# A graph transformer layer on one core: K projected ahead of Q, key rows loaded earlier, fills issued by ScalarE, and the scratch of Q and K in runs of 256 tokens

### Which function is being tuned?

```python
xn = _layernorm(x)
# graph part: w[e] = dinv[src] * dinv[dst], self loops added; in the kernel a dense count matrix
h = agg(xn @ W1 + b1)
h = relu(gamma * (h - mu) * rsqrt(var + 1e-5) + beta)
h = agg(h @ W2 + b2)
# attention, 8 heads of 64
q, k, v = relu(xn @ Wq.T + bq), relu(xn @ Wk.T + bk), xn @ Wv.T + bv
attn = softmax(einsum('bhnd,bhmd->bhnm', q, k) / (k.sum(-1, keepdims=True) + 1e-6))
o = einsum('bhnm,bhmd->bhnd', attn, v) @ Wo.T + bo
x = x + h + o
x = x + experts(_layernorm(x))       # top 2 of 64, capacity 512
```

### What does the change do?

The K projections come first and the Q projections after them, so the key sums follow the first four projections. Two score steps stand inside the last Q projection, whose PSUM banks move out of their way. From the third load on, key rows are loaded two to three blocks ahead of their comparison, and the weights of K and Q are loaded at blocks 3 and 5. The six fills of the count copies are issued by ScalarE on semaphores of their own. The scratch of Q and K is laid out as [level, run, row, 256 tokens] instead of [level, row, 1280 tokens]; stores and stack loads follow it. The bias of V is no longer added to V, but to the divided attention output. The order of layer norm factors, weight splits and key comparisons on VectorE changes in the V stage. The third column range is divided ahead of the counts, and its sums are spread after the third column block of the output projection. The first eight scatters use two copies only.

```diff
-    q_dram = nc.dram_tensor("q_scratch", [2, D, TP], F32, kind="Internal").ap()
-    k_dram = nc.dram_tensor("k_scratch", [2, D, TP], F32, kind="Internal").ap()
+    q_dram = nc.dram_tensor("q_scratch", [2, TP // RUN, D, RUN], F32, kind="Internal").ap()
+    k_dram = nc.dram_tensor("k_scratch", [2, TP // RUN, D, RUN], F32, kind="Internal").ap()
...
         PARTS = [(0, 4), (4, NB)]
+        QK_BANK = [n % 4 for n in range(18)] + [4, 5, 7, 3, 4, 5]
         KEY_V = 8
         KEY_QK = [0, 1, 2, 2, 3, 4, 4, 5, 5]
+        KEY_LOAD = {1: 2, 2: 3, 4: 4, 5: 5, 6: 6, 7: 7, 8: 8, 9: 9}
         KEY_FULL = KEY_V + KEY_QK[-1]
         CL_SET = [0, 1, 2, 3, 4, 0, 1, 4, 0, 1]
         IDX_CHUNKS = [0, 1, 2, 4, 6, 8, 10, 12] + list(range(13, NKC + 1))
-        COPY_OF = [0, 1, 0, 1] + [(2, 0, 1)[c % 3] for c in range(EC - 4)]
+        COPY_OF = [0, 1] * 4 + [(2, 0, 1)[c % 3] for c in range(EC - 8)]
...
-            for r, w in enumerate((WqT, WkT)):
+            def load_weight(r, w):
                 sp.wait_ge(w_lo, r + 1)
                 sp.dma_start(WRAW[r][:, :, :], w_view(w)).then_inc(w_in[2 + r], 16)
+            def runs(t):
+                return t.rearrange("p (a t) -> p a t", t=RUN)
             def load_stack(h, slot, half):
                 rows = bass.ds(h * DH, DH)
                 part = slice(half * DH, (half + 1) * DH)
-                sp.dma_start(QS[slot][part, :, :].bitcast(F32),
-                             q_dram[:, rows, :].rearrange("l d t -> d l t")).then_inc(stack_in[slot], 16)
-                sp.dma_start(KS[slot][part, :].bitcast(F32), k_dram[half, rows, :]).then_inc(stack_in[slot], 16)
+                for l in range(2):
+                    sp.dma_start(runs(QS[slot][part, l, :].bitcast(F32)),
+                                 q_dram[l, :, rows, :].rearrange("a d t -> d a t")).then_inc(stack_in[slot], 16)
+                sp.dma_start(runs(KS[slot][part, :].bitcast(F32)),
+                             k_dram[half, :, rows, :].rearrange("a d t -> d a t")).then_inc(stack_in[slot], 16)
...
                 sp.dma_start(v_dram[:, :, blk(b)], VV[:, :, b, :].bitcast(F32)).then_inc(v_out, 16)
-                if b >= 2:
-                    load_keys(b)
-            for j in range(2 * NPAIR):
-                sp.wait_ge(qk_lo, NT * (j + 1))
-                pr, d = j % NPAIR, (q_dram if j < NPAIR else k_dram)
-                sp.dma_start(d[0, blk(pr), :], QH[j % 2][:, :].bitcast(F32)).then_inc(qk_out[j % 2], 16)
-                sp.dma_start(d[1, blk(pr), :], QL[j % 2][:, :].bitcast(F32)).then_inc(qk_out[j % 2], 16)
-                for n in range(KEY_V + KEY_QK[j] + 2, min(KEY_V + KEY_QK[j + 1] + 2, KEY_FULL)):
-                    load_keys(n)
-                if j == NPAIR + 1:
-                    sp.wait_ge(v_out, 16 * NB)
-                    sp.wait_ge(qk_out[0], 32 * (NPAIR // 2 + 1))
-                    load_stack(0, 0, 0)
-                    load_stack(0, 0, 1)
-                    load_values(0, 0)
-            sp.wait_ge(qk_out[0], 32 * NPAIR)
-            sp.wait_ge(qk_out[1], 32 * NPAIR)
+                if b in KEY_LOAD:
+                    load_keys(KEY_LOAD[b])
+                if b == 3:
+                    load_weight(0, WkT)
+                if b == 5:
+                    load_weight(1, WqT)
             def load_half(n):
                 if n >= 2:
                     sp.wait_ge(key_part, n - 1)
...
                 sp.dma_start(krow_half[n % 2][:, :],
                              row_bcast(key_flat[first_key:first_key + HALF * EP])).then_inc(krow_half_in[n % 2], 16)
+            for j in range(2 * NPAIR):
+                if j == 2 * NPAIR - 1:
+                    sp.wait_ge(key_cmp, KEY_FULL - 1)
+                    load_half(0)
+                    load_half(1)
+                if j == NPAIR + 1:
+                    sp.wait_ge(v_out, 16 * NB)
+                    sp.wait_ge(qk_out[0], 32 * (NPAIR // 2 + 1))
+                    load_stack(0, 0, 0)
+                    load_stack(0, 0, 1)
+                    load_values(0, 0)
+                sp.wait_ge(qk_lo, NT * (j + 1))
+                pr, d = j % NPAIR, (k_dram if j < NPAIR else q_dram)
+                for l, q in enumerate((QH, QL)):
+                    sp.dma_start(d[l, :, blk(pr), :].rearrange("a d t -> d a t"),
+                                 runs(q[j % 2][:, :].bitcast(F32))).then_inc(qk_out[j % 2], 16)
+                for n in range(KEY_V + KEY_QK[j] + 2, min(KEY_V + KEY_QK[j + 1] + 2, KEY_FULL)):
+                    load_keys(n)
+            sp.wait_ge(qk_out[0], 32 * NPAIR)
+            sp.wait_ge(qk_out[1], 32 * NPAIR)
             load_stack(1, 1, 0)
             sp.wait_ge(s_ready, 1)
             load_stack(1, 1, 1)
...
-            def fill(m):
...
-                if m >= 2:
-                    gp.wait_ge(fill_out[m % 2], 16 * (m // 2))
-                gp.dma_start(rows[:, k * n:(k + 1) * n, :],
...
             def scatter(c):
                 r = COPY_OF[c]
                 if c % KCOLS == 0 and c // KCOLS in IDX_CHUNKS:
                     gp.wait_ge(idx_ready, IDX_CHUNKS.index(c // KCOLS) + 1)
                 if r not in COPY_OF[:c]:
                     gp.wait_ge(dump_out, 16 * NCOPY)
-                    for m in range(2):
-                        gp.wait_ge(fill_out[m], 16 * (r + 1) * FILLS // 2)
+                    for m in range(r * FILLS, (r + 1) * FILLS):
+                        gp.wait_ge(fill_out[m], 16)
                 else:
                     gp.wait_ge(scat_done[r], 16 * COPY_OF[:c].count(r))
...
-            for m in range(5):
-                fill(m)
-            scatter(0)
-            fill(5)
-            for c in range(1, 64):
+            for c in range(64):
                 scatter(c)
...
             def v_high(b):
-                act.wait_ge(v_biased, b + 1)
-                nc.scalar.activation(VV[:, :, bass.ds(b, 1), 0:DH].rearrange("p h a d -> p (h a) d"),
-                                     vt[:, bass.ds(b % 2, 1), :].rearrange("p a (h d) -> p (a h) d", h=H),
+                act.wait_ge(v_ps, b + 1)
+                nc.scalar.activation(VV[:, :, b, 0:DH], PS[:, b % 2 + 2, :].rearrange("p (h d) -> p h d", h=H),
                                      ACT.Copy).then_inc(v_hi, 1)
...
+            def fill(m):
+                r, k = m // FILLS, m % FILLS
+                rows = c_dram[r][0:CSIZE, :].rearrange("(p c k) a -> p c (k a)", p=P, k=ZW)
+                n = CSIZE // (P * ZW * FILLS)
+                act.dma_start(rows[:, k * n:(k + 1) * n, :],
+                              zeros[:, None, :].to_broadcast([P, n, ZW])).then_inc(fill_out[m], 16)
             act.wait_ge(w_in[0], 16)
             weight_high(0)
+            xt_high(0)
             xt_high(1)
             act.wait_ge(w_in[1], 16)
             weight_high(1)
+            act.wait_ge(zeros_set, 1)
+            fill(0)
+            fill(1)
             x_norm(2)
             x_norm(3)
+            fill(2)
             for b in range(NB):
                 v_high(b)
                 if b + 2 < NB:
                     xt_high(b + 2)
-                if b < 3:
-                    x_norm(2 * b + 4)
-                    x_norm(2 * b + 5)
+                for n in ((4, 5), (6,), (7, 8), (9,))[b] if b < 4 else ():
+                    x_norm(n)
+                if b in (0, 2, 4):
+                    fill(3 + b // 2)
...
+            for j in range(2 * NPAIR):
+                pr = j % NPAIR
+                bias = (bk_sb if j < NPAIR else bq_sb)[:, pr:pr + 1]
+                if j >= 2:
+                    act.wait_ge(qk_out[j % 2], 32 * (j // 2))
+                if 2 <= j <= NPAIR:
+                    act.wait_ge(ks_read, j - 1)
+                if j == NPAIR + 1:
+                    act.wait_ge(ks_ps, 1)
+                for t, (c0, w) in enumerate(TILES):
+                    n = NT * j + t
+                    act.wait_ge(qk_ps, n + 1)
+                    nc.scalar.activation(QF[j % 2][:, c0:c0 + w], PS[:, QK_BANK[n], 0:w], ACT.Relu, bias=bias)
+                    nc.scalar.activation(QH[j % 2][:, c0:c0 + w], PS[:, QK_BANK[n], 0:w], ACT.Relu,
+                                         bias=bias).then_inc(qk_act, 1)
+                    if n == NT * (2 * NPAIR - 1):
+                        exp_step(0, 0)
...
-            def v_bias(b):
-                ve.wait_ge(v_ps, b + 1)
-                V.tensor_tensor(one(vt[:, bass.ds(b % 2, 1), :]), one(PS[:, bass.ds(b % 2 + 2, 1), :]), bv_all[:, :],
-                                ALU.add).then_inc(v_biased, 1)
...
+            ve.wait_ge(bias_in, 16)
+            for b in range(NB):
                 h1_bias(b)
                 if b == 1:
                     compare_keys(0)
                 v_low(b)
-                xt_low(b + 2)
+                if b + 2 < NB:
+                    xt_low(b + 2)
                 if b == 0:
-                    ln_factors(4, NB)
-                elif b > 1:
-                    compare_keys(b - 1)
```

(142 more changed lines are left out.)

75 lines of the change are left out of this document (22 added, 53 removed).

### Where does the old version spend its time?

One profiled execution on the slowest core, in us unless ns is written; L12 is line 12 of the kernel. 1 busy time (PEld: TensorE's weight loads), 2 busy tenths in 40 slices (PEclk: granted clock), 3 DMA queues, 4 the chain that ended last, 5 costly groups with the idle time before them and its releaser, 6 DMA issues.

```text
span 682.3 us, 10274 instructions
## 1 busy us (share of the span) xinstructions
PE 634.3 (93%) x3731; PEld 546.8 (80%) x3731; DVE 519.0 (76%) x1195; ACT 363.0 (53%) x597; POOL 373.4 (55%) x218
## 2 busy tenths in 40 slices
PE   2993989999899999999999999999899999899997
PEld 2772868887799998999899989977677888688874
DVE  5872875533799989998999899977990986565675
ACT  2240135432688898888889888973332044300450
POOL 2235887866587878787868688881327800000000
PEclk9997889988899999999999999998899999899999
DMA  9898868888766473738273821117581000200004
GB/s 297 328 388 251 185 154 244 228 219 230 160 127 123 67 122 65 124 46 142 41 136 32 146 24 2 2 2 279 207 277 58 1 1 5 65 0 1 1 0 150
DMA packets 104230, 84.10 MB, mean 123 GB/s; under 512 B 70461, under 2 KB 83023, under 8 KB 104182
## 3 DMA queue, kind: packets, MB, share of 16 engines
q1 hardware_dynamic: 34834, 72.54, 36.4%
q0 software_dynamic: 68672, 10.23, 13.4%
q10 hardware_dynamic: 676, 0.69, 0.4%
HBM read 54.85 MB, written 28.24 MB: 122 GB/s over the span
## 4 chain that ended last, share of the span: by engine, by line
PE 75%; DVE 14%; DMA 4%; issue 3%; ACT 2%; SPq 1%; DVEq 0%; ACTq 0%
PE PS L1302 14%; PE PS L1377 13%; PE PS L1403 12%; PE PS L1390 12%; PE PS L1569 6%; PE PS L1497 3%; PE PS L1454 3%; PE PS L1533 3%; PE PS L1619 2%; DMA wraw<-in_L_gnn_W_dram 2%; DMA krow<-key_scratch 2%; DVE sn L973 2%; PE PS L1342 1%; DVE pt1l L981 1%; DVE key_eq L867 1%
## 5 line engine op out<-in xcount | busy, mean ns | idle before, releaser
L525 POOL DMA_INDIRECT count_scratch<-key_val,key_idx x160 | 322.9, 2018 | 90.9 <-DMA count_scratch<-key_val,key_idx 50.2
L973 DVE TENSOR_SCALAR_CACHE_REDUCE sn<-PS,negr 128x1250 f32<-128x1250 f32 x80 | 121.4, 1518 | 19.3 <-PE PS L1377 18.3
L636 ACT ACTIVATE pr<-sn,negmax 128x1250 f32<-128x1250 f32 x80 | 106.7, 1334 | 9.9 <-DVE sn L973 9.5
L1377 PE MATMUL PS<-ks,qs 128*128 128x512 f32 (+1 forms) x480 | 107.9, 361 | 3.9 <-DVE sn L973 3.8
L1390 PE MATMUL PS<-ident,pr 128*128 128x128 f32 x800 | 104.1, 275 | 2.4 <-ACT pr L636 1.7
L1390 PEld LDWEIGHTS PS<-ident,pr 128*128 128x128 f32 x800 | 89.7, 141 | 9.9 <-ACT pr L636 2.5
L1377 PEld LDWEIGHTS PS<-ks,qs 128*128 128x128 f32 x480 | 80.6, 194 | 16.3 <-DVE sn L973 5.3
L646 ACT ACTIVATE pt1h<-PS 128x512 fp32r<-128x512 f32 x80 | 55.0, 701 | 19.6 <-PE PS L1390 19.2
L981 DVE TENSOR_TENSOR pt1l<-PS,pt1h 128x512 fp32r<-128x512 f32 x80 | 62.2, 815 | 2.1 <-ACT pt1h L646 2.0
L646 ACT ACTIVATE pt0h<-PS 128x512 fp32r<-128x512 f32 x80 | 55.3, 702 | 15.7 <-PE PS L1390 14.9
L981 DVE TENSOR_TENSOR pt0l<-PS,pt0h 128x512 fp32r<-128x512 f32 x80 | 62.0, 815 | 0.2 <-ACT pt0h L646 0.2
(11 more groups left out here) (212 smaller groups left out, 1336.5 us busy)
## 6 DMA issues: line engine op xcount, KB each, us to landing
qs<-q_scratch SPq DMA_DIRECT2D x16, 640.0 KB, 6.2
count_scratch<-zeros POOLq DMA_DIRECT2D x6, 1600.0 KB, 12.8
cl<-count_scratch SPq DMA_DIRECT2D x30, 320.0 KB, 5.2
krow<-key_scratch SPq DMA_DIRECT2D x13, 500.0 KB, 6.2
v_scratch<-VV SPq DMA_DIRECT2D x10, 512.0 KB, 5.2
ks<-k_scratch SPq DMA_DIRECT2D x16, 320.0 KB, 7.0
vs<-v_scratch SPq DMA_DIRECT2D x8, 640.0 KB, 4.0
krow_half<-key_scratch SPq DMA_DIRECT2D x14, 250.0 KB, 3.4
```

The source lines that it names most:

```text
L525: nc.gpsimd.indirect_dma_start(out=c_dram[r], out_offset=bass.IndirectOffsetOnAxis(ap=key_idx[0:EP, c:c + 1], axis=0), in_=key_val[0:EP, c ...
L636: nc.scalar.activation(PR[i % 2][:, 0:T], SN[i % 2][:, :], ACT.Exp, scale=-1.0, bias=negmax[:, i % 2:i % 2 + 1], accum_out=rowsum[:, bass. ...
L973: V.tensor_scalar(SN[i % 2][:, :], ps_flat[:, 0:T], negr[:, bass.ds(g, 1)], None, ALU.mult, ALU.min, accum_out=negmax[:, i % 2:i % 2 + 1]) ...
L1377: last = MM(PS[:, t, 0:w], QS[s][:, part, blk(i % NB)], KS[s][:, c0:c0 + w], start=part == 0, stop=part == 1)
```

### How fast was the old version?

| | before |
|---|---|
| median of 3 runs | 683.86 us (682.11 to 686.09) |
| time of the profiled execution | 684.15 us |
| its span | 682.3 us |
| TensorE matmuls busy | 634.3 us (93%) |
| VectorE busy | 519.0 us (76%) |
| ScalarE busy | 363.0 us (53%) |
| GpSimd busy | 373.4 us (55%) |
| mean granted TensorE clock | 0.964 |
| DMA packets, bytes | 104,230, 84.10 MB |
| packets under 2 KB | 83,023 |

### What was expected?

TensorE, busy for 93% of the span, was taken to bound the kernel, so only its waits and lower-clock stretches could be won: 684 - 9 - 7 - 5 + 1 = 664 us, with a range of 654 to 676 us.

### Faster or slower?

The kernel now needs 1.3% less time.

The changed kernel took 674.38 us (median of 4 runs, 673.46 to 675.61), against 683.44 us before (4 runs, 682.11 to 686.09). The ratio is 0.9872, with a 95% interval of 0.9839 to 0.9905: 1.3% faster, some 9 us. The profiled execution has a span of 671.4 us against 682.3 us, 10.9 us less. The profiled execution is the fastest of the four, so its gain is a little larger than that of the medians. The range held the time, but the gain is less than half of the 20 us forecast.

What follows compares the result with a forecast made beforehand.

Steps and rivals of the forecast that it cites:

- The V stage: Value and H1 stage: of some 13 us of wait and 2.7 us of lower clock, 9 us won.
- The way into attention: After the last key sums: two score steps inside last Q projection, key sums four projections earlier, 7 us won.
- about 1 us: Cost of 1 KB instead of 5 KB runs in scratch traffic and of key sums spread among K projections.
- The output projection: TensorE's wait there for four VectorE counts: third normalisation ahead of the counts wins 5 us.
- The scatters: Ahead of the counts, which need them all: could hold part of the gain back; no size given.
- The slower side: ScalarE blocks issuing fills, short runs slow every stack load: all gains lost, 690 us; slower by over 0.5%: chance 0.05.

### Why was the prediction wrong?

**The main cause of the measured gain** is that the V stage (the matmuls of V and H1) ends 18.4 us sooner, at 75.5 us instead of 93.9 us. In the kernel before, SyncE asked for the third load of key rows only behind the store of V's third block, at 50.5 us, and VectorE waited 16.7 us for it with TensorE behind. Part of that lateness was the issuing itself: VectorE had finished the third block at 40.9 us, but the second V store took 7.38 us to issue and the third began at 45.67 us:

```profile
38.24 7.38 SPq L388 DMA_DIRECT2D v_scratch<-VV  x1
...
45.67 4.81 SPq L388 DMA_DIRECT2D v_scratch<-VV  x1
...
50.52 5.44 SPq L366 DMA_DIRECT2D krow<-key_scratch  x1
```

In the changed kernel the third load goes out at 33.9 us, VectorE waits 2.2 us for key rows, TensorE is busy from 23 to 72.8 us without a gap, and the projections start at 80.3 us instead of 96.2 us. How the 15.9 us are shared out is shown only in part. With the key rows asked for late and the weights early, VectorE waited 13.4 us for key rows again, of 18.3 us before, and the projections started 7.1 us later than in the changed kernel; with the key rows late alone 4.5 us later, with the bias of V on VectorE again 4.0 us later. With the weights early alone, or the fills on GpSimd alone, it was 1.9 and 1.8 us, and edits that leave this stage alone moved it by up to 2.9 us, so these two show nothing, and the first three show an effect but not its exact size. The weights of H1 also landed 3.3 us sooner (at 13.2 us, not 16.5 us). All of it undone at once was not tried. In the time itself none of these parts is resolved: even with both load changes undone the ratio was 0.9861, against 0.9872 for the changed kernel.

**The V stage, forecast at 9 us, gave 15.9 us.** The mechanism, VectorE behind the load of key rows and TensorE behind VectorE, was right and the term too small. I counted 13 us of wait and 2.7 us of lower clock and took a good third off for full DMA engines, but they were full in the changed kernel too (share 1.07) and TensorE never waited: what counts is whether the one load that is needed is asked for in time. That the undiminished sum of 15.7 us would have met the 15.9 us is partly chance, as a new wait of 4.8 us ahead of K and the other edits are in the 15.9 us as well.

**The way into attention, forecast at 7 us won, cost 2.5 us.** From the start of the projections to the first values matmul the kernel before took 86.1 us (182.3 - 96.2) and the changed one 88.6 us. The two score steps inside the last projection do win: with them put behind it the stage took 93.0 us, 4.4 us more (4 to 7 us against the seven kernels with the steps inside). What failed is the cost set against them, "about 1 us" for runs of 1 KB and for the key sums among the K projections. With the scratch of Q and K in whole rows of 5 KB the stage took 83.6 and 84.7 us in two kernels, against 86.0 to 89.0 us in seven with runs of 1 KB, so the runs cost some 4 us in it. Some 2 to 3 us remain, and two rows are near them. Even with whole rows TensorE waits 1.9 and 2.0 us for the K stack at the first score step, where before it had landed in time. And the first two projections take 16.77 us at a mean granted clock of 0.83, while before the first six took 43.28 us; at the 7.04 us of one at full clock these are 2.7 and 1.0 us too long. The clock reads low after the 4.8 us wait ahead of K. That this wait is its cause is argued, not shown. The slow projections beside the key sums are no new loss: two of 8.6 us each stand in the chain of the kernel before as well.

**The output projection, forecast at 5 us, gave nothing against the kernel before.** The prediction took a shorter projection for a sooner end. The projection did become shorter by about what was forecast: its last matmul starts 37.1 us behind the last values matmul, and before 41.7 us. But the first graph sum behind it needs VectorE's counts, and dividing the third range ahead of them moved their start from 16.6 to 23.2 us behind the last values matmul. So the graph sum starts no sooner (42.8 us behind, before 43.0 us), waits 6.1 us on its way for what VectorE makes from the counts, and its last matmul starts 96.6 us behind where it was 94.1 us, a loss of 2.5 us. This is the step that failed: TensorE's wait for four counts was counted as won, and the same four counts, made later, hold TensorE a little further on.

**The scatters** were named in the prediction as what could hold a part back. In the profiled executions of the kernel before and the changed kernel they don't: VectorE never waits there for a load of the count copies. They do hold the changed kernel with the order around the output projection put back. There VectorE waits 4.9 us for these loads, and the graph sum comes 102.5 us behind the last values matmul, so against that the new order is worth the 5.1 us at the graph sum. They also hold the kernel with whole rows, where VectorE waits 5.9 us for them. In all nine kernels with the new order the graph sum's last matmul starts within 1.1 us of the later of two marks: 86 us behind the last scatter, or 96.5 us behind the last values matmul. Two of the nine ran after the rule was written down. For the changed kernel these are 535.0 and 538.7 us (measured 538.8), so the second rules; for whole rows 543.5 and 535.9 us (543.2), so the first does. The test: with whole rows and 8 of 160 scatters left out, the graph sum came 5.5 us sooner and the span went from 677.0 to 672.1 us, with attention 1.8 us later.

**Taken together**, the three stages of the profiled executions gave 15.9, -2.5 and -2.5 us, 10.9 us in all, where 9, 7 and 5 us less 1 us of cost were forecast. That the time still fell inside the range is luck: the V stage gave 6.9 us more than its term, and this made up for part of what the other two terms didn't bring.

**The runs of 256 tokens (1 KB)** cost TensorE's path some 4 us, but the ratios with and without them (0.9872 and 0.9885) can't be told apart. In the run with whole rows and all the scatters the last one started at 457.5 us and held the end. Whether whole rows slow the scatters stays open: with runs the last one started at 449.0 to 457.5 us.

**The slower side**, ScalarE blocked by the fills, didn't happen: TensorE never waited from 23 to 72.8 us.

### What carries over to other kernels?

A load that its engine's list asks for late, behind stores that wait for their data, comes late by all of that; asking for it two or three blocks ahead took nearly all of the wait away here even with full DMA engines. Before counting a wait as won, look at what needs the work that moves behind it: here the same counts held TensorE at the projection before and at the graph sum after. Two paths meet at the graph sum, and each of them set it in one or the other of these kernels, so write down both. Undoing one of several causes of a stall gives back only a part, and marks that move by 2.9 us without a reason can't share out a bundle finely.

### What did the runs show of the hardware that was not expected?

- Issuing a store on SyncE is not always short, and a full DMA share alone doesn't decide it. The first three V stores took 4.18, 7.38 and 4.81 us to issue in the kernel before, and 0.64, 0.53 and 0.51 us in the changed one, where the fourth and fifth took 0.51 us too; the DMA shares from 40 to 60 us are 1.05 and 1.08. With key rows late and weights early the first four took 0.64, 1.64, 4.19 and 3.84 us, with the weights early alone the first three 0.64, 0.53 and 1.14 us. What makes an issue long is not shown.
- A merged row of the timeline can mislead: with the key rows late four stores stand in one row of 20.29 us, but each took 0.64 us or less, and the rest is waiting for blocks of V.
- A DMA share above 1.0 and a TensorE without a gap go together for 49.8 us.
- Pieces of 1 KB instead of 5 KB made the same stage some 4 us longer (two kernels against seven). In one pair of executions the stores of Q's high and low part landed in 6.4 and 7.7 us (median, from 120 to 170 us) with the runs, and in 5.2 and 6.4 us with whole rows.
